# Padding a mixture-of-experts router's small operands from 16 to 128 partitions

## The edit

The partition dimension of `selr`, `sel`, `b2s`, `b2h`, `b2l` and `combT` grows from 16 to 128, and `comb` gets 128 columns for each token tile instead of 16. The added rows and columns are zeros: GpSimd writes them with three memsets, two of them before `sel` and `b2` are loaded and one before `comb` is written, each with a semaphore. The lines of the matmuls at 571, 583 and 584 stay as they are; their operands are 128 rows deep.

```diff
-        selr, at = place("selr", [2 * E, MH], F32R, at)
+        selr, at = place("selr", [P, MH], F32R, at)
...
-        b2h, at = place("b2h", [2 * E, D], F32R, at)
-        b2l, at = place("b2l", [2 * E, D], F32R, at)
+        b2h, at = place("b2h", [P, D], F32R, at)
+        b2l, at = place("b2l", [P, D], F32R, at)
...
-        comb, at = place("comb", [P, GT, 2 * E], F32R, at)
-        combT, at = place("combT", [2 * E, GW], F32R, at)
+        comb, at = place("comb", [P, GT, P], F32R, at)
+        combT, at = place("combT", [P, GW], F32R, at)
...
-        sel, at = place("sel", [2 * E, MH], F32, region_w)
-        b2s, at = place("b2s", [2 * E, D], F32, at)
+        sel, at = place("sel", [P, MH], F32, region_w)
+        b2s, at = place("b2s", [P, D], F32, at)
...
-            sp.wait_ge(S["wc_lo"], 2)
-            sp.dma_start(sel[:], sel_in).then_inc(S["sel_raw"], 16)
+            sp.wait_ge(S["sel_clear"], 2)
+            sp.dma_start(sel[0:2 * E, :], sel_in).then_inc(S["sel_raw"], 16)
...
-                        last = pe.transpose(ps[0:2 * E, T1, t * P:(t + 1) * P], comb[:, t, :].bitcast(F32), ident[:])
+                        last = pe.transpose(ps[:, T1, t * P:(t + 1) * P], comb[:, t, :].bitcast(F32), ident[:])
...
-                    act.activation(combT[:], ps[0:2 * E, T1, :], ACT.Copy).then_inc(S["r_copied"], 1)
+                    act.activation(combT[:], ps[:, T1, :], ACT.Copy).then_inc(S["r_copied"], 1)
...
+            dve.wait_ge(S["comb_clear"], 1)
             dve.tensor_copy(comb[:, :, 0:E], pick1[:]).then_inc(S["r_comb_hi"], 1)
...
+            pool.wait_ge(S["wc_lo"], 2)
+            pool.memset(sel[:], 0.0).then_inc(S["sel_clear"], 1)
+            pool.memset(b2s[:], 0.0).then_inc(S["sel_clear"], 1)
             for k in range(KC):
                 pool.wait_ge(S["w1_hi"], k + 1)
                 rest_of(w1l[:, k], w1raw[:, k], w1h[:, k], "w1_lo")
...
+            pool.wait_ge(S["down_done"], NG * FC)
+            pool.memset(comb[:].bitcast(F32), 0.0).then_inc(S["comb_clear"], 1)
             for pair in range(2):
```

More of the change, by code:

```diff
@@ L243, in build_program @@
                  "w1_hi w1_lo w2_hi w2_lo sel_hi rt_hi rt_lo r_consts r_bias r_scores r_scored r_best r_found "
-                 "r_comb_hi r_chain r_gap r_second r_comb r_turned r_copied "
+                 "sel_clear comb_clear r_comb_hi r_chain r_gap r_second r_comb r_turned r_copied "
                  "e_pre e_silu e_sel e_mult e_hi e_lo e_down"
```

## The program it belongs to

```python
def _L1_ffn_ref(x, gate_w, gate_b, bias, w1, b1, w2, b2):
    E, TOP_K, D, H = (8, 2, 256, 176)
    xf = x.reshape(-1, d)
    scores = xf @ gate_w.T + gate_b + bias
    top_scores, top_idx = jax.lax.top_k(scores, TOP_K)
    gates = jax.nn.softmax(top_scores, axis=-1)
    comb = jnp.sum(jax.nn.one_hot(top_idx, E, dtype=gates.dtype) * gates[..., None], axis=1)
    h = jax.nn.silu(jnp.einsum('td,ehd->teh', xf, w1) + b1)
    y = jnp.einsum('teh,edh->ted', h, w2) + b2
    out = jnp.einsum('ted,te->td', y, comb)
```

## Where the time went without the edit

| what | value |
|---|---|
| time, median of three | 288.92 us |
| profiled execution: its own time, and the span of its slowest core | 288.35 us, 286.3 us |
| TensorE busy, share of the span | 259.8 us, 91% |
| VectorE, ScalarE, GpSimd busy | 194.1, 116.2, 103.7 us |
| selection matmuls (line 571), 11 | 4.9 us, 473 ns each |
| bias matmuls (lines 583, 584), 4 and 4 | 1.5 and 1.1 us |
| GpSimd idle before its first low half of w1, which starts at 174.46 us | 24.86 us |
| GpSimd idle before its product at 220.48 us (line 1396) | 18.57 us |

### One profiled run, no edit

How to read it: one execution, slowest core, us unless ns; L and a number is a source line. 1 busy time by engine, 2 the same in 40 slices (tenths; PEclk the granted TensorE clock), 3 DMA queues, 4 the chain that set the end, 5 groups by cost and what they waited for, 6 DMA issues and landing times.

```text
span 286.3 us, 4005 instructions; the slowest of 8 cores (285.6 to 286.3 us)
## 1 busy us (share of the span) xinstructions
PE 259.8 (91%) x1433; PEld 215.7 (75%) x1433; DVE 194.1 (68%) x401; ACT 116.2 (41%) x198; POOL 103.7 (36%) x131
## 2 busy tenths in 40 slices
PE   6699396999999999999999999999998779999991
PEld 4588275977877887888888988898887448768891
DVE  3859979899999985625895424379645884553545
ACT  2377631333443433514414336553435601633412
POOL 2236663767878784002390004404101144100002
PEclk9689868999999999999999999999999999999997
DMA  6932110111322001300000075000000000000002
GB/s 146 260 120 86 55 56 0 56 55 57 110 78 90 0 2 60 124 2 0 0 2 1 0 219 201 0 2 1 0 2 0 0 1 2 0 0 2 0 0 73
DMA packets 8466, 13.35 MB, mean 47 GB/s; under 512 B 1376, under 2 KB 7536, under 8 KB 8192
## 3 DMA queue, kind: packets, MB, share of 16 engines
q1 hardware_dynamic: 8448, 13.11, 14.7%
HBM read 12.58 MB, written 0.52 MB: 46 GB/s over the span
## 4 chain that ended last, share of the span: by engine, by line
PE 57%; DVE 22%; issue 8%; POOL 7%; ACT 3%; DMA 2%; SPq 1%; DVEq 0%; POOLq 0%
PE ps L330 18%; PE ps L332 16%; PE ps L331 16%; POOL weight L1333 5%; DVE code L910 4%; DVE field L915 4%; PE ps L346 2%; DVE hl L1025 2%; DMA bq<-bqkv 2%; PE ps L571 1%; DVE code L922 1%; DVE xl L867 1%; DVE hid L1019 1%; DVE xn L859 1%; ACT xh L645 1%
## 5 line engine op out<-in xcount | busy, mean ns | idle before, releaser
L330 PE MATMUL ps<-xl,wfh 128*128 128x512 f32 (+1 forms) x136 | 54.1, 397 | 3.9 <-DVE hid L1019 2.4
L332 PE MATMUL ps<-xh,wfl 128*128 128x512 f32 (+1 forms) x136 | 52.6, 386 | 0.0
L331 PE MATMUL ps<-xh,wfh 128*128 128x512 f32 (+1 forms) x136 | 52.3, 385 | 0.0
L1333 POOL TENSOR_TENSOR weight<-code,sc 128x384 f32<-128x384 fp8e4 x32 | 39.4, 1250 | 17.4 <-DVE code L922 17.4
L718 ACT ACTIVATE hh<-hid 128x512 fp32r<-128x512 f32 x32 | 20.2, 632 | 49.5 <-DVE hid L1019 49.5
L1025 DVE TENSOR_TENSOR hl<-hid,hh 128x512 fp32r<-128x512 f32 x32 | 30.3, 947 | 14.7 <-ACT hh L718 14.7
L330 PE MATMUL ps<-wfl,hh 128*128 128x256 f32 x128 | 36.5, 285 | 0.8 <-issue 0.7
L331 PE MATMUL ps<-wfh,hh 128*128 128x256 f32 x128 | 36.2, 283 | 0.0
L332 PE MATMUL ps<-wfh,hl 128*128 128x256 f32 x128 | 36.1, 282 | 0.0
L1019 DVE TENSOR_TENSOR hid<-hid,ps 128x512 f32<-128x512 f32 x32 | 21.7, 677 | 18.9 <-PE ps L332 13.5
L330 PEld LDWEIGHTS ps<-xl,wfh 128*128 128x128 f32 x136 | 26.3, 194 | 9.9 <-DVE hid L1019 4.1
(11 more groups left out here) (183 smaller groups left out, 569.6 us busy)
## 6 DMA issues: line engine op xcount, KB each, us to landing
pk<-packed SPq DMA_DIRECT2D x16, 192.0 KB, 2.6
sc<-scales SPq DMA_DIRECT2D x16, 192.0 KB
w1raw<-w SPq DMA_DIRECT2D x1, 1408.0 KB, 8.4
w2raw<-w SPq DMA_DIRECT2D x1, 1408.0 KB, 12.2
x<-x_in SPq DMA_DIRECT2D x4, 256.0 KB, 5.4
wcraw<-wl SPq DMA_DIRECT2D x1, 1024.0 KB, 6.5
waraw<-wqkv SPq DMA_DIRECT2D x3, 256.0 KB, 6.0
out<-x SPq DMA_DIRECT2D x2, 256.0 KB, 2.4
```

The costliest lines, as they stand in the source:

```text
L330: pe.matmul(dst, ah, bl, start=start and k == 0, stop=False, skip_group_check=not group_check)
L331: pe.matmul(dst, ah, bh, start=False, stop=False, skip_group_check=not group_check)
L332: last = pe.matmul(dst, al, bh, start=False, stop=stop and k == n - 1, skip_group_check=not group_check)
L1333: last = pool.tensor_tensor(w[:, :, nib, :], low[:, :, 1 - nib, :], sc[s][:], ALU.mult)
```

## Measured

Run time went down by 1.6%.

The kernel now takes 284.44 us (median of 283.8 to 284.59) where the kernel before took 288.85 us beside it: a ratio of 0.9844 with a 95% interval of 0.9827 to 0.9861, so 4.41 us less. The forecast was 284.1 us, in a range of 283.4 to 286.0. Executions in which one die had a lower granted clock than the other are not compared: one of the four of the kernel with all thin matmuls cut back, and all three of the one with only the bias matmuls cut back.

The account below looks back on a forecast made before the run. TensorE was taken to set the pace in the expert stage; thirteen excursions at 0.38 us give 4.9 us, counted as 4.8 us after a little loss where VectorE follows selections, for 284.1 us, range 283.4 to 286.0.

Parts of the forecast that it names:

- The main cause: Expert stage, TensorE: thirteen excursions from 128 rows to 16 and back, about 0.38 us each, so 4.9 us should go.
- Why a change of rows costs time: Selection and bias matmuls: changing the number of rows keeps the next weights from loading under the running matmul, about 0.38 us per excursion.
- That the gain lay on the path: Expert stage: nearly all 4.9 us shortens the path, as TensorE is busy 10.00 us, VectorE 4.71 and ScalarE 4.17.
- zeroing off the path: GpSimd's memsets fall into its idle 24.86 and 18.57 us; subtracting the same 1,408 columns takes 3.24 us there.
- The rival of the prediction: Expert stage and router: loss stays with each tensor change; transposes and wider copies add 0.6 us, 289.5 us; slower: 0.03.

## Looking back

### Why the prediction was right, and which term it missed

**The main cause: TensorE no longer changes the number of rows.** The prediction read a loss of 0.38 us out of the distances between matmul starts wherever the stream went from 128 rows to 16 and back, counted thirteen such excursions, and expected 4.9 us. From the router's transposes to the start of the last matmul TensorE needed 32.98 us before and 27.95 us after, on every core: 5.03 us, or 0.387 us for each excursion. With all padding kept and only the matmuls that select the gates and add the bias cut back to 16 rows, a core at granted clock 1.00 needed 32.98 us again, so neither the wider copies nor the wider transposes made the gain.

**Why a change of rows costs time.** The prediction said that the next weights can't then be loaded under the running matmul. The weight loads bear that out, for about half of the price: between matmuls of 128 rows the load of a selection started 0.11 us ahead of its matmul (255.46 and 255.57 us), while with the 16 rows put back load and matmul started together (257.53 us), on the way in and again on the way out (257.95 us). Two loads that are not hidden make 0.22 of the 0.39 us. The rest, an estimate from the same rows, is empty time ahead of the two loads: the matmul at 257.32 us has 256 columns, which take 0.12 us, and the load comes at 257.53 and not at 257.44, and the load at 257.95 comes 0.08 us after the selection's load (0.11 us) and columns (0.23 us) are through. Why TensorE holds the load back that long is not shown. With 64 rows the stretch was 32.96 us, as much as with 16; row counts between 64 and 128 were not run. With only the bias matmuls at 16 rows it was 29.51 us, 1.56 us for four excursions of two matmuls each, which fits a price for each excursion and not for each matmul.

The Trainium skill, "TensorE: Matmul & The Clock Gate", section "The mechanism", says in its list of what overlaps that a weight load overlaps with running matmuls only when the row groups differ; ahead of the list it names a second case, a load into the background weight buffer. The traces don't fit the list alone: loads ran 0.11 us ahead between matmuls on the same 128 rows, and didn't where 16 or 64 rows met 128. There the measurement decides; whether the loads went into that buffer no trace shows.

**That the gain lay on the path.** The prediction counted nearly all of it, since VectorE and ScalarE had room. TensorE stayed busy for all 10.00 us from 255 to 265 us, with VectorE at 3.85 us and ScalarE at 3.90 us. That step held.

**The step that failed: zeroing off the path.** The prediction put the memsets into GpSimd's idle 24.86 us and priced them at nothing. GpSimd was idle there, but VectorE was not: while the 1.30 us memset ran, VectorE's two normalisations took 2.73 us in place of 1.70, and TensorE's wait behind them grew from 0.5 to 1.5 us. With the two memsets moved some 30 us later, behind GpSimd's subtractions for the experts' weights w1, the pair took 1.70 us and the kernel 283.43 us, against 284.44 us. The term "zeroing" was 1.0 us, not 0. The third memset, of `comb`, which runs 0.53 us in the idle 18.57 us, held nothing up: the VectorE subtraction beside it took 0.68 us before and after. In the total the miss hardly shows, because the prediction took 4.8 us off and 4.41 us came; that it came so near is in part luck.

The Trainium skill, "SBUF — State Buffer", section "SBUF: two separate sides", says that GpSimd shares one of VectorE's two pairs of ports under an exclusive lock, held for a whole instruction, so that a VectorE instruction in a mode that needs both pairs fully blocks while a GpSimd one that started first has it. The trace agrees in the order and the length: the second normalisation starts at 148.52 us, 0.01 us after the memset of `sel`, and ends at 149.95 us, 0.14 us after it. In which mode it ran no trace shows.

**What the sum leaves.** 5.03 less 1.0 us is 4.0 us, where the medians differ by 4.41 us and the slowest cores' spans by 3.7 us. On average over the eight cores the router's transposes start 0.9 us later after the change (246.9 and 246.0 us), which fits the 1.0 us. The cores of one execution differ by up to 2.3 us (280.3 to 282.6 us after), so the remaining 0.4 us is not put down to anything.

**The rival of the prediction.** It held that the loss belonged to each change of tensor, and that wider transposes would cost 0.6 us. The four transposes took 0.60 us in both kernels and the copy behind them 0.59 in place of 0.57 us, and the gaps went with the rows: that rival is out.

### What to carry to other kernels

Read a TensorE-bound stretch by the distances between matmul starts, not by busy time: TensorE was busy 32.98 of 32.98 us and still lost 5 us at thirteen excursions from 128 rows to 16 and back. A few thin matmuls in a stream of full ones are worth padding to the same number of rows, when the zeros can be written where nobody waits, and padding to 64 of 128 rows brought nothing. Before work goes into the idle time of GpSimd, look at what VectorE does in that time, and what waits for it.

### What the runs showed of the hardware that was not expected

A GpSimd instruction can hold up VectorE for most of its own length. Beside the memset, all kernels show it at two more places. A subtraction of VectorE (line 1025) that elsewhere takes 0.69 us took 4.98 us, from 142.32 to 147.30 us, while a subtraction on GpSimd ran from 142.12 to 146.74 us. Right behind it the first of the two normalisations took 1.38 us, where one alone takes 0.40, while the next subtraction on GpSimd ran from 146.71 to 148.45 us; so the 1.70 us of the pair before the change was itself a pair held up. What moving these would bring was not tried.

With the matmuls at 16 rows again and the padding in place, six of eight cores were granted only 0.57 to 0.80 of the clock between 255 and 260 us, with TensorE busy throughout ahead of it (6.00 of 6.00 us from 250 to 256 us on core 5). The kernel before, with the same 16-row matmuls, had 1.00 there in its profile, and so had the one with 64 rows. What made the clock fall stays open.
